# Attention block, 16 images on one core: batch loop written out, four small steps moved

## The chip, the core and the metric

The kernel runs on 1 core of one Trainium2 chip. The metric is the device time of one launch in microseconds (us). Before the change it is 3659.23 us, the median of 3 runs (3659.04 to 3661.16).

## What is computed

Input x has 16 images, 512 channels, 32x32 places (s = 1024). In float32:

```
xn  = groupnorm(x, 32 groups, eps 1e-5) * norm_g + norm_b
q, k, v = split(qkv_w @ xn + qkv_b, 3)            # 8 heads of 64 channels
w   = softmax((q * scale)^T (k * scale))          # 1024 x 1024 a head, scale = 64 ** -0.25
a   = w @ v                                       # by head, back to 512 x 1024
out = x + proj_w @ a + proj_b
```

## The kernel before

**Precision.** Every product but the turns is made from two float16 halves of each operand (hi and lo, the lo being what the cast left over), as three matmuls (hi hi, lo hi, hi lo) added up in PSUM. So each of q, k, v, attention and normalised x needs a hi (cast on DVE or ACT) and a lo (subtraction on POOL, or on DVE for the turned probabilities).

**Steps.** A batch (one image) is 64 steps, `t` = 0 to 63: 4 pairs of heads, 16 tiles each, a tile being 128 queries of one head. In step `t` the engines do: PE the scores of tile t+2 (L332), the turn of tile t's probabilities (L354, 16 transposes), then either a dense chunk (L268: a half of q, k or v of the next pair, or of the output projection, in an even step) or attention's matmuls (L342, in an odd step two blocks of keys, 12 matmuls); ACT the hi half of the turned tile (L498) and the exponential of tile t+2 (L487); DVE the row maximum of tile t+2 (L603) and then the lo half of the turned tile, in two pieces (L610). There are two buffers for scores, for probabilities and for turned tiles, so PE's turn of tile t+1 waits for DVE's two pieces of tile t (`pT_lo`), and these stand behind the maximum of tile t+2, which waits for PE's scores. What is written by hand besides is tied to step numbers: `dense_schedule` says in which step each chunk is made, `split_step` in which its halves are split, `STATS_STEPS`, `NORMALISE_STEPS`, `XN_HI_STEPS`, `X_STEPS` and `AFFINE_STEP` place the next batch's group norm.

**Normalisation's scale.** In step 25 PE sums the variances by group, POOL inverts the deviation (L798), and in step `AFFINE_STEP` DVE makes the scale and the shift by three tiny operations on 128x4 numbers that wait for each other (`gn_affine`, L595, L597, L599). The first that reads them is `normalise` in step 34.

**Exchange of queries and keys.** A head's matmuls run on one half of PE's rows; for the other half of the keys SyncE (SP) copies q and k to the other 64 partitions (`swap_q` L870, `swap_k` L877, two DMAs each), one step after the split of the chunk's second half. `swap_k` waits for POOL's lo of k (`qkv_lo`). It is issued in steps 10, 28, 40 and 60; the score tiles of the next pair begin in steps 14, 30, 46 and 62 and wait for it there (L370, L371).

**The reciprocals' bounce.** In step 8n+4 `spread_rows` waits until ACT has kept the turned row sums (`rows_kept`), writes 4 KB to DRAM (L910), waits until that has landed (L911), and reads it back broadcast over the partitions with two DMAs (L914). `scale_att` (L623) on DVE needs it in step 8n+8. SP is one in-order queue, so what stands behind the bounce waits for its landing too. In steps 28 and 60 both are due, and the bounce stands first:

```
if t % 8 == 4 and not (first and t < 8):
    spread_rows(b, t // 8 - 1)
```

**The loop.** On all five engines batches 0 and 15 are written out (they lack some chunks), and batches 1 to 14 are a loop of 14 rounds (`in_loop`, L258); a wait in the loop compares with a register that is worked out ahead of it, and a wait outside with a constant.

Of the kernel before, what the change touches and what calls it, by code (L numbers as in the profile page):

```python
# [43 lines left out]
XN_HI_STEPS = [42, 44, 45, 46, 48, 50, 51, 52]  # L44
X_STEPS = [0, 0, 0, 0, 4, 6, 8, 10, 12, 14, 16, 18, 43, 45, 46, 47]
X_BUFS = 4
AFFINE_STEP = 26

QKV = [("q", 0), ("k", 0), ("q", 1), ("k", 1), ("v", 0), ("v", 1)]  # L50
# [2 lines left out]
def begun(count):  # L53

    return not isinstance(count, int) or count > 0
# [17 lines left out]
def split_step(chunk):  # L73

    at, kind, _, part = chunk
    return at + 1 if (kind, part) == ("k", 1) else at + 2

def attention_block(nc, x, norm_g, norm_b, qkv_wT, qkv_b, proj_wT, proj_b, out):
    B, C, S = x.shape  # L80
# [20 lines left out]
    def dense_of(first, last):  # L101

        kept = [d for d in DENSE if not (first and d[1] == "p") and not (last and (d[1] == "g" or d[2] == 4))]
        return list(enumerate(kept))

    def dense_base(b):
        return FIRST_DENSE if is_batch(b, 0) else b * PER_BATCH
# [4 lines left out]
    with ExitStack() as ctx:  # L112
# [6 lines left out]
        def sem(name):  # L119
            return ctx.enter_context(nc.semaphore(name))  # L120
# [69 lines left out]
        const_ready = sem("const_ready")  # L190
# [61 lines left out]

        block = ctx.enter_context(nc.Block())

        def in_loop(engine, batch):

            batch(0, True, False)
            with engine.Fori(1, B - 1) as b:  # L258
                batch(b, False, False)
            batch(B - 1, False, True)  # L260

        @block.tensor
        def _(pe):
# [6 lines left out]
            def wait_bank_left(b, before):  # L271

                _, kind, pair, part = before
                if kind == "p":
                    pe.wait_ge(proj_biased, N_PROJ * b - N_PROJ + part + 1)
                elif kind == "g":
                    pe.wait_ge(gn_done, 20 * b + (33, 37)[part])
                else:
                    pe.wait_ge(qkv_full, 24 * b + 6 * pair + QKV.index((kind, part)) + 1)
# [42 lines left out]
            def score_tile(t):  # L322

                buf, head, q0 = t // NT % 2, t % 2, t % NT // 2 * P
                for j, (i, k) in enumerate(((0, 0), (1, 0), (0, 1))):
                    for bank in range(2):
                        rows = slice(bank * HD, (bank + 1) * HD)
                        if head == bank:
                            q, keys = q_nat, k_nat[rows, buf, k, bank * HALF:(bank + 1) * HALF]
                        else:  # L330
                            q, keys = q_swap, k_swap[rows, buf, k, :]
                        last = nc.tensor.matmul(scores[:, t % 2, bank * HALF:(bank + 1) * HALF],  # L332
                                                q[rows, buf, i, q0:q0 + P], keys, start=j == 0, stop=j == 2)
                last.then_inc(scores_ready, 1)
# [14 lines left out]
            def turn_tile(t):  # L349

                for s in range(ST):
                    for bank in range(2):
                        rows = slice(bank * HD, (bank + 1) * HD)
                        last = nc.tensor.transpose(turned[:, bank, s * HD:(s + 1) * HD],  # L354
                                                   probs[rows, t % 2, s * P:(s + 1) * P], ident[rows, rows])
                        if s == ST - 1:
                            last.then_inc(turned_ready, 1)

            def turn_rows():

                nc.tensor.transpose(dense[0:8, 0:P], recip[:, :], ident[:, :]).then_inc(rows_turned, 1)  # L361

            def batch(b, first, final):
                for t in range(TB):

                    pe.wait_ge(probs_ready, TB * b + t + 1)
                    if not (final and t + 2 >= TB):
                        if (t + 2) % NT == 0:
                            pair = (t + 2) // NT
                            pe.wait_ge(q_swapped, 32 * CT * b + 32 * (pair + 1))  # L370
                            pe.wait_ge(k_swapped, 32 * CT * b + 32 * (pair + 1))  # L371
                        score_tile(t + 2)

                    if begun(count := TB * b + t):

                        pe.wait_ge(const_ready, 1)
                        pe.wait_ge(pT_lo, count)
                    turn_tile(t)
                    for i, chunk in dense_of(first, final):  # L380
                        if chunk[0] == t:
                            if i == 0:
                                wait_bank_left(b - 1, BEFORE[-1])
                                if first:
                                    pe.wait_ge(w_ready, len(W_PARTS))
                            else:
                                wait_bank_left(b, dense_of(first, final)[i - 1][1])

                            rows = (t - 4) // 8
                            if not (first and rows < 1) and (i == 0 or dense_of(first, final)[i - 1][1][0] <= 8 * rows + 3):  # L390
                                pe.wait_ge(rows_kept, HB * b + rows)
                            dense_chunk(b, chunk, dense[:, :])
                    if not (first and t < 8):

                        dense_steps = [chunk[0] for _, chunk in dense_of(first, final)]
                        s = t % 8
                        if t // 2 * 2 in dense_steps:
                            blocks = [s - 1, s] if t % 2 else []
                        else:  # L400
                            blocks = [s]
                        if 0 in blocks:
                            pe.wait_ge(pT_lo, TB * b + (t - s))
                            if begun(count := HB * b + t // 8 - 1):
                                pe.wait_ge(att_scaled, count)
                            if t % NT >= 8:
                                pe.wait_ge(qkv_lo, 24 * b + 6 * (t // NT) + 6)
                        for block_of_keys in blocks:
                            attend(t, block_of_keys)
                        if t % 8 == 3:  # L410
                            pe.wait_ge(recip_ready, HB * b + t // 8)
                            wait_bank_left(b, [chunk for _, chunk in dense_of(first, final) if chunk[0] <= t][-1])
                            turn_rows()
# [9 lines left out]
            pe.wait_ge(k_swapped, 32)  # L423
            score_tile(0)
            score_tile(1)
            in_loop(pe, batch)

            pe.wait_ge(recip_ready, HB * B)
            wait_bank_left(B - 1, dense_of(False, True)[-1][1])
# [14 lines left out]
        def _(act):  # L444
# [56 lines left out]
            def keep_rows(b, half):  # L501

                act.wait_ge(rows_turned, HB * b + half + 1)
                nc.scalar.activation(recip_turned[:, :], dense[0:8, 0:P], ACT.Copy).then_inc(rows_kept, 1)  # L504
# [42 lines left out]
                    weights_hi(i + 1)  # L547
            exp_tile(0, 0)
            exp_tile(0, 1)
            in_loop(act, batch)  # L550
            keep_rows(B - 1, HB - 1)
            base = PER_BATCH * (B - 1) + len(dense_of(False, True))
            for part in range(N_PROJ):
# [4 lines left out]
        def _(dve):  # L558
# [118 lines left out]
            def batch(b, first, final):  # L677
                for t in range(TB):
# [38 lines left out]
                    for i, chunk in dense_of(first, final):  # L717
                        if chunk[0] == t and chunk[1] == "g":
                            (gn_mean, gn_variance)[chunk[3]](b, dense_base(b) + i)
                    if not final and t == AFFINE_STEP:  # L720
                        gn_affine(b)
# [27 lines left out]
                    weights_lo(i + 3)  # L749
            max_tile(0, 0)  # L750
            max_tile(0, 1)
            in_loop(dve, batch)
            scale_att(B - 1, HB - 2)
            invert_sums(B - 1, HB - 1)
            bias_att(B - 1, HB - 2)
# [7 lines left out]
        def _(pool):  # L763
# [72 lines left out]
                xn_split_lo(-1, n)  # L836
            for chunk in BEFORE[2:]:
                qkv_split_lo(-1, chunk)
            in_loop(pool, batch)
            att_split_lo(B - 1, HB - 2)  # L840
            att_split_lo(B - 1, HB - 1)
            for part in range(N_PROJ):
# [4 lines left out]
        def _(sp):  # L847
# [68 lines left out]

            def batch(b, first, final):
                for t in range(TB):
                    if t % 8 == 4 and not (first and t < 8):
                        spread_rows(b, t // 8 - 1)  # L920
                    for i, chunk in dense_of(first, final):
                        at, kind, pair, part = chunk
                        if kind in "qk" and part == 1 and split_step(chunk) + 1 == t:
                            (swap_q if kind == "q" else swap_k)(b, pair)
                        if at + 1 == t and kind == "p":
                            store(b, part)
                        if at - 1 == t and kind == "p":
                            load_residual(b, part)
                    if not final and t in X_STEPS:
                        for k in [k for k, s in enumerate(X_STEPS) if s == t]:  # L930
                            load_x(b, k)
                    if t == 53:
                        move_spare(b, first, final)
# [11 lines left out]
            swap_q(-1, 4)  # L945
            swap_k(-1, 4)
            sp.dma_start(w_proj_in, proj_wT.rearrange("(c p) o -> p c o", p=P)).then_inc(w_proj_loaded, 16)
            in_loop(sp, batch)
            spread_rows(B - 1, HB - 1)
            for part in range(2):  # L950
                load_residual(B, part)
# [36 lines left out]
```

## Time and profile before

| | us |
|---|---|
| median of 3 runs | 3659.23 |
| the profiled execution, its own time | 3660.54 |
| its span | 3658.6 |
| PE busy | 3522.5 (96%) |
| DVE busy | 2996.6 (82%) |
| ACT busy | 2668.5 (73%) |
| POOL busy | 929.8 (25%) |

A matmul's record overlaps the next one's (its end is modelled), so PE's busy share says that something is in flight, not that the array is full. Batches are about 224 us long, 64 steps of 2.8 us (odd) and 4 us (even, with a chunk).

### The profile page before, as it was taken

The numbers are of one execution on the slowest core, as the hardware profiler recorded it, in microseconds if no ns is written. First come the engines' busy times: TensorE is split into PE (matmuls) and PEld (weight loads), VectorE is DVE, ScalarE is ACT, GpSimd is POOL, SyncE is SP. The second block draws the span as 40 slices with busy tenths as digits, with TensorE's granted clock in tenths as the row PEclk, the third lists the DMA queues.
The fourth block names the chain that finished last, engine by engine and source line by source line (L and its number), as shares of the span: only waits on it lengthen the run. The fifth ranks groups of instructions, "written<-read, shape, count | busy, mean of one in ns | idle before, by whom it ended". The sixth has DMA issues, their size and how long they took to land.

```text
span 3658.6 us, 104078 instructions
## 1 busy us (share of the span) xinstructions
PE 3522.5 (96%) x39616; PEld 1969.1 (54%) x39616; DVE 2996.6 (82%) x4423; ACT 2668.5 (73%) x4873; POOL 929.8 (25%) x794
## 2 busy tenths in 40 slices
PE   6999999999999999999999999999999999999998
PEld 3555555555555555555555555555555555555554
DVE  7888888788887888878878888888878888888785
ACT  5777777777677776777767777777777777777775
POOL 3122322323222232222312223222232322223222
PEclk9999999999999999999999999999999999999999
DMA  3122221221212212122221212212122221222112
GB/s 107 37 56 66 70 77 39 68 76 59 85 31 72 73 59 86 38 73 65 65 83 46 76 51 75 73 55 73 48 80 65 62 84 36 73 73 63 51 31 84
DMA packets 186010, 236.43 MB, mean 65 GB/s; under 512 B 18560, under 2 KB 112768, under 8 KB 185472
## 3 DMA queue, kind: packets, MB, share of 16 engines
q1 hardware_dynamic: 185472, 229.20, 21.3%
q8 instruction: 345, 5.65, 0.6%
q14 instruction: 193, 1.58, 0.1%
HBM read 136.33 MB, written 34.08 MB: 47 GB/s over the span
## 4 chain that ended last, share of the span: by engine, by line
PE 84%; DVE 4%; DMA 3%; issue 3%; ACT 2%; SPq 2%; POOL 0%; DVEq 0%; ACTq 0%; POOLq 0%
PE dense L268 35%; PE scores L332 19%; PE att_acc L342 16%; PE turned L354 14%; DMA k_swap<-k_nat 2%; DVE pT L610 1%; DMA recip_dram<-recip_turned 1%; SPq L914 1%; ACT probs L487 1%; DVE neg_max L603 1%; SPq L877 1%; ACT pT L498 1%; PE dense L361 0%; DVE mean_scaled L597 0%; PE scores L268 0%
## 5 line engine op out<-in xcount | busy, mean ns | idle before, releaser
L603 DVE TENSOR_REDUCE neg_max<-scores 128x1 f32<-128x1024 f32 x1024 | 1251.6, 1222 | 565.0 <-PE scores L332 562.9
L498 ACT ACTIVATE pT<-turned 128x512 f16<-128x512 f32 x2048 | 1111.4, 595 | 583.0 <-PE turned L354 578.0
L610 DVE TENSOR_TENSOR pT<-turned,pT 128x512 f16<-128x512 f32 x2048 | 1308.6, 680 | 18.1 <-ACT pT L498 9.7
L487 ACT ACTIVATE probs<-scores,neg_max 128x1024 f32<-128x1024 f32 x1024 | 1144.3, 1117 | 30.9 <-DVE neg_max L603 28.4
L332 PE MATMUL scores<-k_nat,q_nat 64*128 64x512 f16 x3072 | 840.1, 380 | 58.2 <-DMA k_swap<-k_nat 29.4
L332 PE MATMUL scores<-k_swap,q_swap 64*128 64x512 f16 x3072 | 840.6, 381 | 0.0
L354 PEld LDWEIGHTS turned<-ident,probs 64*128 64x128 f32 x16384 | 658.1, 139 | 326.5 <-issue 218.0
L342 PE MATMUL att_acc<-pT,v_sb 128*64 128x512 f16 x6144 | 764.9, 384 | 0.0
L354 PE MATMUL turned<-ident,probs 64*128 64x64 f32 x16384 | 695.7, 224 | 47.6 <-DVE pT L610 45.1
L268 PE MATMUL dense<-xn,w_qkv 128*128 128x512 f16 x3048 | 717.0, 386 | 3.3 <-ACT recip_turned L504 3.0
L268 PEld LDWEIGHTS dense<-xn,w_qkv 128*128 128x128 f16 x3048 | 281.5, 99 | 333.0 <-issue 24.4
L342 PEld LDWEIGHTS att_acc<-pT,v_sb 128*64 128x64 f16 x6144 | 304.0, 109 | 243.0 <-issue 2.2
L775 POOL TENSOR_TENSOR v_sb<-qkv,v_sb 128x512 f16<-128x512 f32 x128 | 148.2, 1158 | 981.9 <-DVE v_sb L659 981.9
L332 PEld LDWEIGHTS scores<-k_nat,q_nat 64*128 64x128 f16 x3072 | 210.8, 94 | 293.3 <-issue 214.7
L268 PE MATMUL dense<-w_qkv,xn 128*128 128x128 f16 x6096 | 362.4, 219 | 0.0
L268 PEld LDWEIGHTS dense<-w_qkv,xn 128*128 128x128 f16 x6096 | 340.8, 98 | 8.5
L268 PE MATMUL dense<-att,w_proj 128*128 128x512 f16 x1488 | 342.7, 380 | 0.0
L332 PEld LDWEIGHTS scores<-k_swap,q_swap 64*128 64x128 f16 x3072 | 210.3, 94 | 236.7 <-ACT probs L487 145.4
L775 POOL TENSOR_TENSOR q_nat<-qkv,q_nat 128x512 f16<-128x512 f32 x128 | 156.9, 1225 | 640.6 <-DVE q_nat L659 640.6
L775 POOL TENSOR_TENSOR k_nat<-qkv,k_nat 128x512 f16<-128x512 f32 x128 | 155.4, 1214 | 570.4 <-DVE k_nat L659 570.4
L792 POOL TENSOR_TENSOR out_sb<-out_sb,resid 128x512 f32<-128x512 f32 x128 | 162.4, 1269 | 377.1 <-ACT out_sb L456 375.4
L268 PEld LDWEIGHTS dense<-att,w_proj 128*128 128x128 f16 x1488 | 135.8, 98 | 155.4
(65 smaller groups left out, 1716.6 us busy)
## 6 DMA issues: line engine op xcount, KB each, us to landing
x_in<-x SPq DMA_DIRECT2D x240, 256.0 KB, 3.1
q_swap<-q_nat SPq DMA_DIRECT2D x128, 256.0 KB, 3.4
recip_rows<-recip_dram SPq DMA_DIRECT2D x256, 128.0 KB, 3.0
resid<-x SPq DMA_DIRECT2D x128, 256.0 KB, 3.1
out<-out_sb SPq DMA_DIRECT2D x128, 256.0 KB, 2.4
k_swap<-k_nat SPq DMA_DIRECT2D x128, 128.0 KB, 2.4
att<-att_spare SPq DMA_DIRECT2D x32, 256.0 KB, 3.0
pT<-qkv_wT SPq DMA_DIRECT2D x3, 768.0 KB, 7.3
```

Source lines behind the costliest of these rows:

```text
L268: last = nc.tensor.matmul(dst, w(i), r(k), start=n == 0 and j == 0, stop=n == count - 1 and j == 2)
L332: last = nc.tensor.matmul(scores[:, t % 2, bank * HALF:(bank + 1) * HALF], q[rows, buf, i, q0:q0 + P], keys, start=j == 0, stop=j == 2)
L342: last = nc.tensor.matmul(att_acc[head * HD:(head + 1) * HD, :], v_sb[:, buf, s, i, head * HD:(head + 1) * HD], pT[:, half % 2, k, s, head ...
L354: last = nc.tensor.transpose(turned[:, bank, s * HD:(s + 1) * HD], probs[rows, t % 2, s * P:(s + 1) * P], ident[rows, rows])
L487: nc.scalar.activation(probs[:, t % 2, :], scores[:, t % 2, :], ACT.Exp, bias=neg_max[:, t % 4:t % 4 + 1], accum_out=row_sum[:, t // 8 % 2 ...
L498: nc.scalar.activation(pT[:, t // 8 % 2, 0, :, t % 2, q0:q0 + HD], turned[:, bank, :].rearrange("p (s q) -> p s q", q=HD), ACT.Copy).then_ ...
L603: nc.vector.tensor_reduce(neg_max[:, t % 4:t % 4 + 1], scores[:, t % 2, :], AX.X, ALU.max, negate=True).then_inc(max_ready, 1)
L610: split = nc.vector.tensor_tensor(part[1], turned[:, bank, :].rearrange("p (s q) -> p s q", q=HD), part[0], ALU.subtract)
L775: nc.gpsimd.tensor_tensor(lo, full, hi, ALU.subtract).then_inc(qkv_lo, 1)
L792: nc.gpsimd.tensor_tensor(out_sb[:, part % 2, :], out_sb[:, part % 2, :], resid[:, part % 2, :], ALU.add)\
L877: sp.dma_start(k_swap[others, pair % 2, :, :], k_nat[rows, pair % 2, :, keys]).then_inc(k_swapped, 16)
L914: sp.dma_start(recip_rows[head * HD:(head + 1) * HD, :].rearrange("p (q c) -> p q c", c=P), by_head[head].partition_broadcast(HD)).then_in ...
```

## The change

- `in_loop` becomes `in_order`: all 16 batches are written out on each engine, batch numbers are Python integers, and every wait compares with a constant.
- The wait for `const_ready` ahead of each turn goes (one such wait at PE's start stays).
- `AFFINE_STEP` is 30 where it was 26.
- In SP's batch the exchange of q and k is issued ahead of `spread_rows` of the same step, by a loop over the chunks of its own. Only in steps 28 and 60 do both fall together, so only there does an order change.

```
-AFFINE_STEP = 26
+AFFINE_STEP = 30
...
-        def in_loop(engine, batch):
-
-            batch(0, True, False)
-            with engine.Fori(1, B - 1) as b:
-                batch(b, False, False)
-            batch(B - 1, False, True)
+        def in_order(batch):
+
+            for b in range(B):
+                batch(b, b == 0, b == B - 1)
...
                     if begun(count := TB * b + t):
-
-                        pe.wait_ge(const_ready, 1)
                         pe.wait_ge(pT_lo, count)
...
             def batch(b, first, final):
                 for t in range(TB):
+                    for i, chunk in dense_of(first, final):
+                        at, kind, pair, part = chunk
+                        if kind in "qk" and part == 1 and split_step(chunk) + 1 == t:
+                            (swap_q if kind == "q" else swap_k)(b, pair)
                     if t % 8 == 4 and not (first and t < 8):
                         spread_rows(b, t // 8 - 1)
                     for i, chunk in dense_of(first, final):
                         at, kind, pair, part = chunk
-                        if kind in "qk" and part == 1 and split_step(chunk) + 1 == t:
-                            (swap_q if kind == "q" else swap_k)(b, pair)
                         if at + 1 == t and kind == "p":
                             store(b, part)
```

How the order moves, at the three places. First PE, from the turn of step 63 to the first chunk of the next batch (inside the loop before, between two written-out batches after; the lines are 2 lower after). Before, the round's end:

```order
L354 MATMUL turned<-ident,probs 128x64 [waits pT_lo,const_ready]
L354 MATMUL turned<-ident,probs 128x64 x15
L342 MATMUL att_acc<-pT,v_sb 64x512 x12
L258 REGISTER_ALU
L258 COMPARE_AND_BRANCH
```

After, the same place between batches 1 and 2:

```order
L352 MATMUL turned<-ident,probs 128x64 [waits pT_lo]
L352 MATMUL turned<-ident,probs 128x64 x15
L340 MATMUL att_acc<-pT,v_sb 64x512 x12
L330 MATMUL scores<-k_nat,q_nat 128x512 [waits probs_ready]
L330 MATMUL scores<-k_swap,q_swap 128x512
```

The branch and its register operation are gone on PE, as on the other four engines; the scores of the next batch's step 0 follow directly.

Second SP, steps 59 to 60 (q_swap of step 59, then the bounce and k_swap of step 60). Before:

```order
L870 DMA q_swap<-q_nat 64x2048 [waits qkv_lo]
L870 DMA q_swap<-q_nat 64x2048
L910 DMA recip_dram<-recip_turned 8x128 [waits rows_kept]
L911 REGISTER_ALU
L914 DMA recip_rows<-recip_dram 64x4x128 [waits rows_out]
L914 DMA recip_rows<-recip_dram 64x4x128
L873 REGISTER_ALU
L877 DMA k_swap<-k_nat 64x2x512 [waits qkv_lo]
L877 DMA k_swap<-k_nat 64x2x512
```

After:

```order
L866 DMA q_swap<-q_nat 64x2048 [waits qkv_lo]
L866 DMA q_swap<-q_nat 64x2048
L873 DMA k_swap<-k_nat 64x2x512 [waits qkv_lo]
L873 DMA k_swap<-k_nat 64x2x512
L906 DMA recip_dram<-recip_turned 8x128 [waits rows_kept]
L910 DMA recip_rows<-recip_dram 64x4x128 [waits rows_out]
L910 DMA recip_rows<-recip_dram 64x4x128
```

The two k_swap DMAs, with their wait for POOL's lo of k, now stand ahead of the bounce's three DMAs and two waits.

Third DVE, where `gn_affine` stands. Before, at the end of step 26:

```order
L640 CAST att_spare<-att 128x512 [waits att_moved]
L645 REGISTER_ALU
L659 CAST q_nat<-qkv 128x512 [waits scores_ready,qkv_full]
L594 REGISTER_ALU
L595 TENSOR_TENSOR xn_scale<-rstd,g_sb 128x4 [waits rstd_ready]
L596 REGISTER_ALU
L597 TENSOR_TENSOR mean_scaled<-g_mean,xn_scale 128x4 [waits gn_done]
L598 REGISTER_ALU
L599 TENSOR_TENSOR xn_shift<-b_sb,mean_scaled 128x4 [waits gn_done]
```

After, in step 30:

```order
L599 TENSOR_REDUCE neg_max<-scores 128x1 [waits scores_ready]
L606 TENSOR_TENSOR pT<-turned,pT 128x8x64 [waits pT_hi] x2
L655 CAST v_sb<-qkv 128x4x128 [waits att_done,qkv_full]
L591 TENSOR_TENSOR xn_scale<-rstd,g_sb 128x4 [waits rstd_ready]
L593 TENSOR_TENSOR mean_scaled<-g_mean,xn_scale 128x4 [waits gn_done]
L595 TENSOR_TENSOR xn_shift<-b_sb,mean_scaled 128x4 [waits gn_done]
```

The three operations move from behind two casts (attention's and q's) to behind one (v's), four steps later.

## Rows read from the trace of the kernel before

**Rows 1.** The page's part 4, the chain that ended last, by engine

```profile
PE 84%; DVE 4%; DMA 3%; issue 3%; ACT 2%; SPq 2%; POOL 0%; DVEq 0%; ACTq 0%; POOLq 0%
```

**Rows 2.** Waits, whole run: engine, line <- releaser: total us, times, longest

```profile
PE turned L354 <- DVE pT L610: 45.1, 47, 2.6
...
PE scores L332 <- DMA k_swap<-k_nat: 29.4, 29, 2.9
...
PE scores L332 <- issue: 27.3, 13, 2.4
```

**Rows 3.** Timeline (start, length, what, [idle before <-releaser]), batch 0's last turn

```profile
267.79 0.66 PE L354 MATMUL turned<-ident,probs 64*128 64x64 f32 x16
...
270.56 0.65 PE L354 MATMUL turned<-ident,probs 64*128 64x64 f32 x14
```

**Rows 4.** Timeline of PE, the first scores behind batch 2's end

```profile
719.29 0.38 PE L332 MATMUL scores<-k_nat,q_nat 64*128 64x512 f16 x1 [2.02 <-issue]
```

**Rows 5.** PE, batch 3's end, and the turns of batch 4's steps 0, 1

```profile
943.62 0.38 PE L332 MATMUL scores<-k_nat,q_nat 64*128 64x512 f16 x1 [2.33 <-issue]
...
944.28 0.96 PE L354 MATMUL turned<-ident,probs 64*128 64x64 f32 x16
...
949.81 0.66 PE L354 MATMUL turned<-ident,probs 64*128 64x64 f32 x16
```

**Rows 6.** Window in it: length, PE, PEld, DVE, ACT, POOL busy, clock, DMA, GB/s

```profile
944.50:947.50 3.00, 3.00 (x21) 1.44 (x19) 2.96 (x5) 2.15 (x4) 0.00 (x0) 0.50 0.04 11
```

**Rows 7.** Timeline, all engines, batch 2's steps 60 to 62 and the next scale

```profile
702.92 0.29 SPq L910 DMA_DIRECT2D recip_dram<-recip_turned  x1
...
702.93 1.16 POOL L775 TENSOR_TENSOR k_nat<-qkv,k_nat 128x512 f16<-128x512 f32 x1 [1.39 <-DVE k_nat L659]
...
704.81 1.93 SPq L914 DMA_DIRECT2D recip_rows<-recip_dram  x2
...
706.86 1.25 SPq L877 DMA_DIRECT2D k_swap<-k_nat  x2
...
710.49 0.37 PE L332 MATMUL scores<-k_nat,q_nat 64*128 64x512 f16 x1 [1.62 <-DMA k_swap<-k_nat]
...
720.30 0.69 DVE L623 TENSOR_TENSOR att<-att_acc,recip_rows 128x512 f32<-128x512 f32 x1 [2.48 <-issue]
```

**Rows 8.** The tile recip_rows, whole run: its DMAs

```profile
DMA to landing us min/median/max: 2.8/3.0/4.1
```

**Rows 9.** Timeline of SP and PE, steps 28 to 30 of batch 2

```profile
595.66 2.23 SPq L877 DMA_DIRECT2D k_swap<-k_nat  x2
...
599.75 0.37 PE L332 MATMUL scores<-k_nat,q_nat 64*128 64x512 f16 x1 [0.65 <-DMA k_swap<-k_nat]
```

**Rows 10.** Timeline of POOL, DVE and PE, steps 26 to 28 of batch 3

```profile
812.39 1.16 POOL L775 TENSOR_TENSOR q_nat<-qkv,q_nat 128x512 f16<-128x512 f32 x1 [2.56 <-DVE q_nat L659]
...
812.42 1.16 DVE L597 TENSOR_TENSOR mean_scaled<-g_mean,xn_scale 128x4 f32<-128x4 f32 x1
...
812.96 0.66 PE L354 MATMUL turned<-ident,probs 64*128 64x64 f32 x16
...
813.61 1.08 DVE L599 TENSOR_TENSOR xn_shift<-b_sb,mean_scaled 128x4 f32<-128x4 f32 x1
...
817.16 0.71 PE L354 MATMUL turned<-ident,probs 64*128 64x64 f32 x16 [1.17 <-DVE pT L610]
```

**Rows 11.** Timeline of PE, turns of steps 27 and 28, batch 15

```profile
3506.15 0.66 PE L354 MATMUL turned<-ident,probs 64*128 64x64 f32 x16
...
3509.02 0.66 PE L354 MATMUL turned<-ident,probs 64*128 64x64 f32 x16
```

**Rows 12.** Timeline of POOL and DVE, step 30 of batch 3

```profile
827.57 1.16 POOL L775 TENSOR_TENSOR v_sb<-qkv,v_sb 128x512 f16<-128x512 f32 x1 [8.98 <-DVE v_sb L659]
...
828.77 1.23 DVE L603 TENSOR_REDUCE neg_max<-scores 128x1 f32<-128x1024 f32 x1 [1.28 <-PE scores L332]
```

**Rows 13.** The page's part 3, queue q8: packets, MB, share of 16 engines

```profile
q8 instruction: 345, 5.65, 0.6%
```

More of the change, by code:

```diff
@@ L425, in _ @@
             score_tile(1)
-            in_loop(pe, batch)
+            in_order(batch)
             pe.wait_ge(recip_ready, HB * B)
@@ L549, in _ @@
             exp_tile(0, 1)
-            in_loop(act, batch)
+            in_order(batch)
             keep_rows(B - 1, HB - 1)
@@ L751, in _ @@
             max_tile(0, 1)
-            in_loop(dve, batch)
+            in_order(batch)
             scale_att(B - 1, HB - 2)
@@ L838, in _ @@
                 qkv_split_lo(-1, chunk)
-            in_loop(pool, batch)
+            in_order(batch)
             att_split_lo(B - 1, HB - 2)
@@ L947, in _ @@
             sp.dma_start(w_proj_in, proj_wT.rearrange("(c p) o -> p c o", p=P)).then_inc(w_proj_loaded, 16)
-            in_loop(sp, batch)
+            in_order(batch)
             spread_rows(B - 1, HB - 1)
```

## The prediction

> **What bounds the kernel now.** I read the page's chain first: 84% of the span is PE's own work, 4% DVE, 3% DMA, 3% "issue" [rows 1]. So PE is the bound, and what can be won is the time in which its stream stands still. The list of waits names the stops [rows 2]: 45.1 us in which a turn waited for DVE's lo half, 29.4 us in which scores waited for the exchanged keys, 27.3 us in which scores waited for nothing that the profile shows. Then I went through PE's timeline with the time from the start of one step's turn to the next turn as the step's length: 2.77 us for step 63 of batch 0 [rows 3]. Over batches 1 to 14 nearly every step has one length in all batches, within 0.02 us: 2.77 to 2.98 in an odd step, 3.94 to 4.25 in an even one. Five steps stand out, and the change touches what stands at each:
>
> - Step 63, the loop's end: scores come after 2.02 us of idle time at the end of batch 2 [rows 4], after none at the end of batch 0 [rows 3].
> - Step 0: 949.81 - 944.28 = 5.53 us in batch 4 [rows 5], 3.95 to 4.00 in the other seven.
> - Steps 61 and 29: the wait for k_swap, 1.62 and 0.65 us in those shown [rows 7, 9].
> - Step 27: 817.16 - 812.96 = 4.20 us, its next turn 1.17 us late for DVE [rows 10].
>
> **Part 1, the loop.** PE's wait on "issue" comes 13 times, 27.3 us [rows 2], once for each jump back in a loop of 14 rounds, 1.9 to 2.4 us each. The entry from batch 0 into the loop and the exit to batch 15, where the code simply goes on, have a step 63 of 2.77 us [rows 3]. So the stop belongs to the jump, not to the work around a batch's end. Written out, there is no jump: 13 x 2.08 = **27 us** gone.
>
> The Trainium skill (Advanced Engine Details and Errata, Control Flow Timing) puts a compare-and-branch at about 108 ns; by that the sum would hold 13 x 0.108 = 1.4 us here in place of 27, and the rest of the stop would have another cause. The trace's 2.08 us speak against it. They go with another page of the Trainium skill (Runtime: NRT & Kernel Launch, Instruction fetch mechanics): a taken branch to code outside the fetched window waits until that code has been fetched.
>
> **Part 2, the clock behind the loop's end.** In 944.5 to 947.5, at the start of batch 4, the granted clock is 0.50 of full speed, which is 1.2 GHz [rows 6]. Before it fell PE had stood still 1.55 us in step 61 and 2.33 us in step 63 [rows 5]. Eight batches (2 and 4 to 10) have it, with a step 0 of 5.27 to 5.64 us, 44.4 in sum: 44.4 - 8 x 3.95 = **12.8 us**. With both stops gone nothing in these batches idles PE for over about 0.3 us, so I take all of it. Bounds: 0, if something else lowers the clock, and 12.8.
>
> **Part 3, k_swap ahead of the bounce.** In step 60 POOL ends k's lo at 702.93 + 1.16 = 704.09. SP is still waiting for the bounce's landing, then issues the broadcast, and k_swap only at 706.86; the scores that want it start at 710.49 after 1.62 us of wait, so they were due at 708.87 [rows 7]. From issue to scores that is 3.63 us; over the 28 such cases it is 3.1 to 4.1, the longest 599.75 - 595.66 = 4.09 [rows 9]. Issued at 704.1, k_swap is there at 707.7, at the latest 708.2: at least 0.7 us ahead. In step 28 it is the same (lo of k ends 1.43 us after the step's turn, scores are due 6.2 after it: 1.43 + 4.09 = 5.5). One of the 29 waits, 2.9 us, is ahead of batch 0 and stays; the others hold 26.5 us [rows 2], of which about 0.05 each is covered anyway by the turn's own wait behind: **25 us**. Late next is DVE's lo half, in a step of 2.77 us, the base that I count from.
>
> Moved behind it is the bounce. Its write waits until k_swap's two issues are out, 704.1 + 1.25 = 705.4, so 2.4 us later than now; then come 1.9 us to its landing, 1.9 for the broadcast's issue [rows 7], and at most 4.1 for its landing [rows 8]: 713.3. DVE's scale wants it from 720.30 - 2.48 = 717.8 [rows 7], or 716.2 once the stop of step 61 is gone. Three us are left, so it costs nothing; without them, DVE and then PE would stop for what the bounce is late. Behind the bounce SP has only the four x loads of step 0, wanted in step 2.
>
> **Part 4, gn_affine in step 30.** In step 26 it meets POOL. mean_scaled starts at 812.42 and takes 1.16 us, until POOL's lo of q ends at 812.39 + 1.16; xn_shift takes 1.08, beside POOL's next operation [rows 10]. These are 128x4 numbers, and the same two take 0.16 each ahead of batch 0, where POOL is idle. So step 27 is 4.2 us in batches 0 to 14; batch 15, with the same casts but no gn_affine, has 3509.02 - 3506.15 = 2.87 [rows 11], and a step 26 that is 0.07 longer. Gain 15 x (1.34 - 0.07) = 19 us. In step 30 one operation of POOL is near, v's lo, 827.57 to 828.73 [rows 12]. By the same pattern mean_scaled is held until 828.75, xn_shift takes 0.16, and the next maximum, now at 828.77 [rows 12], starts about 0.15 us later. An odd step is as long as DVE's chain, so PE loses that, 15 x 0.15 = 2 us. Net **17 us**. Bounds of the price in step 30: nothing, and the 1.34 us of step 27, 20 us in all; mine is near the lower, since one operation of POOL is there and not two.
>
> **Part 5, at nothing.** Constants for registers: batches 0 and 15 have them already and share the loop's step lengths (steps 23, 36 and 42: 2.77, 3.94, 4.09 in each), so the registers' work lies under waits and matmuls. The wait for const_ready stands ahead of pT_lo's, which ends later wherever PE waits for it; where it doesn't wait, turn follows scores without a gap. Batch 0's slow start and batch 15's tail stay.
>
> **Sum.** 27 + 12.8 + 25 + 17 = 82 us. The profiled execution took 3660.5 us, 1.3 above the median: 3578.7, and 3577.4 against the median. I say **3578 us**.
>
> **Rivals.** About 0.2% (7 us) is what a measurement of this kernel can tell from no change.
>
> - **Something shows behind what goes (0.17).** The three operations cost as much in step 30 as in step 26 (+18), as an odd step leaves DVE no slack; or the clock still falls behind a short stop (+13). Against: one operation of POOL, not two [rows 12]. 3585 to 3598, the middle 3591.
> - **k_swap is still late (0.08).** SP's issue, or the q exchange ahead of it, eats the 0.7 us; at worst all 25 us come back, 3603. Against: 4.09 is the longest of 28 [rows 9].
> - **The stop at a batch's end isn't the jump (0.05).** Then writing it out doesn't do what it is for, and 27 + 13 us stay: 3618. This is what the 108 ns of the Trainium skill's Control Flow Timing would lead to. Against: two batch ends without a jump, and without a stop.
> - **Slower: PE starves for instructions (0.03).** Queue q8 moves 5.65 MB of instructions in 345 packets [rows 13], by its size PE's. If PE stood still at the packets' borders once its code is new all the time, 82 / 345 = 0.24 us each would eat the gain, and at 0.4 us the kernel takes 3578 + 138 = 3716. Forty stops at the jump's 2.08 us would do the same. Against: a round of the loop is over 20 packets long, and no step inside one carries such a stop, nor do the written-out batches.
>
> **Numbers.** My forecast has 0.67: 3571 to 3585, for the unknown price in step 30 and for batch 0's start, where the clock is low too and may come back sooner or later. The range that holds 8 in 10 reaches on into the first two rivals: **3569 to 3603**. Faster by over 0.2%: 0.97, all but the last rival; slower 0.02 and within 0.2% 0.01, by how often PE would stop in it.
>
> **What would show it.** Right: PE's waits without the 13 on "issue"; k_swap named once, with 2.9 us; turns waiting for DVE some 17 us less in total; a granted clock of 1.00 from 100 us on; mean_scaled still near 1.1 us, but xn_shift 0.16. Wrong: a new releaser of PE's scores in step 30 or 62, DVE's scale waiting for recip_rows, a step 31 of over 3 us, a first chunk at half the clock, or "issue" ahead of PE's work at even distances.

## The result, and the profile after

The changed kernel takes 3542.86 us, the median of 4 runs (3539.97 to 3544.49), against 3660.19 (3659.04 to 3661.67) before on the same chip: a ratio of 0.9678, 95% interval 0.9662 to 0.9695. It is 117 us faster. The forecast was 82 us faster, 3578, with 3569 to 3603 as its range, so the time lies 26 us below the range.

The first page's busy times and the chain that ended last, of the changed kernel:

```profile
span 3540.5 us, 92870 instructions
...
PE 3482.4 (98%) x39616; PEld 1951.2 (55%) x39616; DVE 2976.3 (84%) x4423; ACT 2669.1 (75%) x4873; POOL 929.2 (26%) x794
...
q8 instruction: 311, 5.10, 0.6%
...
PE 96%; DVE 2%; ACT 0%; issue 0%; POOL 0%; DMA 0%; POOLq 0%; SPq 0%; DVEq 0%
```

PE's own work is 96% of the chain where it was 84% [rows 1]. The queue that carries instructions moved 311 packets where it moved 345 [rows 13]. Most of that difference is the jumps': l_two_a_round below runs nearly as many instructions as the kernel before (104001 against 104078) with 7 jumps fewer, and moves 331, two packets fewer a jump. By that the 13 jumps make 26 of the 34 packets, an estimate; another 4 go with the wait for const_ready (315 packets in c1_const_back).

The list of waits of the changed kernel, PE's rows (us in total, times, longest):

```profile
PE turned L352 <- DVE pT L606: 26.3, 31, 2.6
...
PE scores L330 <- DMA k_swap<-k_nat: 2.8, 1, 2.8
```

PE's row on "issue" is gone (27.3 us, 13 times before), k_swap's is down to the one ahead of batch 0, and the turn's wait for DVE from 45.1 to 26.3 us [rows 2]. SP and POOL in step 60 of batch 2, where [rows 7] were:

```profile
683.26 1.16 POOL L771 TENSOR_TENSOR k_nat<-qkv,k_nat 128x512 f16<-128x512 f32 x1 [1.35 <-DVE k_nat L655]
684.45 1.28 SPq L873 DMA_DIRECT2D k_swap<-k_nat  x2
685.77 0.50 SPq L906 DMA_DIRECT2D recip_dram<-recip_turned  x1
687.59 1.25 SPq L910 DMA_DIRECT2D recip_rows<-recip_dram  x2
...
689.13 0.39 PE L330 MATMUL scores<-k_nat,q_nat 64*128 64x512 f16 x1
```

k_swap is issued 0.03 us after POOL's lo of k ends, and the scores that want it start 4.7 us later with no idle time. PE's turns of steps 61, 62, 63 and the next batch's step 0, at the end of batch 2:

```profile
687.13 0.66 PE L352 MATMUL turned<-ident,probs 64*128 64x64 f32 x16
689.81 0.72 PE L352 MATMUL turned<-ident,probs 64*128 64x64 f32 x16
693.90 0.66 PE L352 MATMUL turned<-ident,probs 64*128 64x64 f32 x16
696.59 0.71 PE L352 MATMUL turned<-ident,probs 64*128 64x64 f32 x16
```

Step 61 is 689.81 - 687.13 = 2.68 us, step 63 2.69. Both are a little shorter than the 2.77 that the forecast counted from. That little is the miss: every odd step that ends on DVE's lo half is 0.09 us shorter, in batches 0 and 15 too. Over the run, by step lengths (118 us in all):

| place | us gained | forecast |
|---|---|---|
| step 63, the jump's stop | 27.0 | 27 |
| step 0 of batches 1 to 14, the clock | 12.1 | 12.8 |
| steps 61 and 29, less what came back in 62 and 30 | 23.9 | 25 |
| steps 27 and 28, less step 31 | 20.4 | 17 |
| 0.09 in 342 steps (30.9), batch 0's slow start and other small ones | 34.5 | 0 |

The last row is the step lengths of the changed kernel with the wait for const_ready put back (c1_const_back below) less its own; the rows above it are the kernel before less that one.

### The profile page after: what moved, and what is told of

Same layout as the page of the kernel before. It is cut to its first block, busy times and chain, and to the rows that moved or that the text cites. A ratio compares the mean times of both kernels' runs of the same rounds, so it can differ in the third digit from the quotient of the medians.

```text
span 3540.5 us, 92870 instructions
## 1 busy us (share of the span) xinstructions
PE 3482.4 (98%) x39616; PEld 1951.2 (55%) x39616; DVE 2976.3 (84%) x4423; ACT 2669.1 (75%) x4873; POOL 929.2 (26%) x794
## 4 chain that ended last, share of the span: by engine, by line
PE 96%; DVE 2%; ACT 0%; issue 0%; POOL 0%; DMA 0%; POOLq 0%; SPq 0%; DVEq 0%
PE dense L266 39%; PE scores L330 21%; PE att_acc L340 20%; PE turned L352 15%; DVE pT L606 1%; PE dense L359 1%; DVE neg_max L599 1%; PE scores L266 0%; PE dense L287 0%; ACT pT L494 0%; POOL xn L776 0%; DVE stats L565 0%; DVE w_qkv L726 0%; DMA pT<-x 0%; DMA k_swap<-k_nat 0%
## 5 line engine op out<-in xcount | busy, mean ns | idle before, releaser
L352 PEld LDWEIGHTS turned<-ident,probs 64*128 64x128 f32 x16384 | 644.9, 139 | 295.1 <-DVE pT L606 165.0
L352 PE MATMUL turned<-ident,probs 64*128 64x64 f32 x16384 | 695.5, 225 | 26.3 <-DVE pT L606 26.3
L266 PE MATMUL dense<-xn,w_qkv 128*128 128x512 f16 x3048 | 703.7, 381 | 1.4
```

What stands on the lines that cost most here:

```text
L266: last = nc.tensor.matmul(dst, w(i), r(k), start=n == 0 and j == 0, stop=n == count - 1 and j == 2)
```

## The experiments

Times are medians, ratios are to the kernel before on the same chip, which ran at 3651 to 3663 us in these comparisons; sums of step lengths come from the profiled executions. The kernel before varies by itself: one execution took 3646 us at a mean granted clock of 0.995, another 3667 at 0.990. So a difference of some 10 us between two changes is read from the steps and not from the ratios.

### The 34 us that the forecast lacked

**c1_const_back**, on the changed kernel:

```
+                        pe.wait_ge(const_ready, 1)
                         pe.wait_ge(pT_lo, count)
```

> The changed kernel with the wait for const_ready put back ahead of each turn. Theory A: the removed wait is the 34 us that the forecast missed, because in the built program the turn's own matmul carries the long fulfilled const_ready while pT_lo is waited for by an instruction of its own ahead of it, so that one more dispatch stands behind the late release: an odd step goes from 2.68 back to 2.77 us and the time from 3543 to 3571-3578. Theory B: the constants in place of registers gave the 34 us: no change, 3543. Theory C: the exchange or the moved scale shifted the engines' phase: no change either.

3575.25 us, ratio 0.9756 (0.974 to 0.9772). Theory A holds, and B and C fall: one wait that had been fulfilled since the first microseconds is worth 32 us. With it put back, the kernel takes what the forecast said, 3571 to 3585.

**c2_order_of_waits**, on the changed kernel:

```
                         pe.wait_ge(pT_lo, count)
+                        pe.wait_ge(const_ready, 1)
```

> The changed kernel with both waits, but pT_lo written first and const_ready second, by which the matmul itself carries pT_lo and the instruction ahead of it const_ready. Theory A (it matters which wait stands last in the queue): as the changed kernel, 3543, odd steps 2.68. Rival D (any further wait instruction costs PE 0.09 us a step): as with the wait put back, 3571-3578, odd steps 2.77.

3544.56 us, ratio 0.9672 (0.9656 to 0.9688), the changed kernel's. The same two waits in the other order cost nothing, so rival D falls. Timelines of PE and DVE in step 23 of batch 3, first c1_const_back, then c2_order_of_waits, then the changed kernel:

```profile
783.60 0.66 PE L352 MATMUL turned<-ident,probs 64*128 64x64 f32 x16
...
784.95 1.28 DVE L607 TENSOR_TENSOR pT<-turned,pT 128x512 f16<-128x512 f32 x2
...
786.37 0.71 PE L352 MATMUL turned<-ident,probs 64*128 64x64 f32 x16
```

```profile
777.86 0.66 PE L352 MATMUL turned<-ident,probs 64*128 64x64 f32 x16
...
779.21 1.28 DVE L607 TENSOR_TENSOR pT<-turned,pT 128x512 f16<-128x512 f32 x2
...
780.54 0.65 PE L352 MATMUL turned<-ident,probs 64*128 64x64 f32 x14
```

```profile
775.45 0.65 PE L352 MATMUL turned<-ident,probs 64*128 64x64 f32 x16
...
776.80 1.28 DVE L606 TENSOR_TENSOR pT<-turned,pT 128x512 f16<-128x512 f32 x2
...
778.13 0.65 PE L352 MATMUL turned<-ident,probs 64*128 64x64 f32 x14
```

DVE starts its lo half 1.35 us after the turn in all three and takes 1.28. The next turn starts 786.37 - 786.23 = 0.14 us after DVE's end in the first, 0.05 in the second and third. The only difference is the release. The order in which the built program keeps the waits shows why; of c1_const_back and of c2_order_of_waits:

```order
L352 MATMUL turned<-ident,probs 128x64 [waits pT_lo,const_ready]
```

```order
L352 MATMUL turned<-ident,probs 128x64 [waits const_ready,pT_lo]
```

The wait that stands last here is the one that the matmul carries; the others are an instruction of their own ahead of it. As the code was written, with pT_lo second, the building turned them round: the late wait became the separate instruction, and the matmul, with a wait for a constant, was dispatched only after it. The instruction is in c1_const_back's trace, once a turn (the line in the code is that of the wait for pT_lo; ns min/median/max):

```profile
L375 PEldq EVENT_SEMAPHORE  x1023: 51/51/51, 49.1 to 3538.1; - x171
```

In the step above it starts at 786.27, 0.04 us behind DVE's end, and the matmul 0.1 us behind that. The Trainium skill (Perfetto Trace Analysis, Identifying Dependency Chains) says that instructions which wait on several engines may have EventSemaphore instructions with the further waits inserted ahead of them, and this trace agrees. The runs add the price, 0.09 us, and that it is paid where the late wait is on the instruction ahead and not where it is on the matmul itself.

**c3_three_waits**, on the changed kernel:

```
+                        pe.wait_ge(const_ready, 1)
+                        pe.wait_ge(w_ready, 1)
                         pe.wait_ge(pT_lo, count)
```

> The changed kernel with const_ready and w_ready (both long fulfilled) waited for ahead of pT_lo; in the built order pT_lo comes first, then w_ready, then the matmul with const_ready. Theory A: two dispatches stand behind the late release, odd steps near 2.77 + 0.09 = 2.86 us, time 3600-3612. If the price is for the first only: as with one, 3571-3578. Theory B: 3543.

3576.82 us, ratio 0.9759 (0.9743 to 0.9776), odd steps 2.77: no more than with one extra wait. In the built program one semaphore instruction holds both pT_lo and w_ready, where the expectation had counted two, so one dispatch stands behind the release as in c1_const_back. What a second separate instruction would cost wasn't measured.

### The jump and the clock

**w_written_only**, on the kernel before: `in_loop` replaced by `in_order` and nothing else.

> The kernel before with all batches written out and nothing else changed (const_ready stays, affine in step 26, bounce ahead of the exchange). Theory A: the jump's 27 us go and up to 13 us for the clock behind it: 3620-3633, odd steps still 2.77. Theory B (constants shorten the waits on PE): odd steps 2.68, and 3590 or less. If the stop at a batch's end isn't the jump: 3660.

3628.22 us, ratio 0.9898 (0.9881 to 0.9914). Step 63 is 2.77 us and step 0 4.00 in all of batches 1 to 14; the odd steps keep their 2.77, so the constants alone shorten nothing that PE waits for. By step lengths the writing out gave 27.0 us in step 63 and 12.1 in step 0, but 31 us in all, since 7.6 went back in steps 29, 30, 61 and 62. There scores still wait for k_swap, and behind two of these waits, of 2.9 us in batch 8 and 2.2 in batch 15, the clock fell (a chunk step of 5.34 and 5.59 us), with no jump near. Other steps moved by a few us both ways (step 52 -2.2, steps 5, 13 and 17 together +2.8).

**l_two_a_round**, on the kernel before:

```
-            with engine.Fori(1, B - 1) as b:
+            with engine.Fori(0, (B - 2) // 2) as n:
+                b = 2 * n + 1
                 batch(b, False, False)
+                batch(b + 1, False, False)
```

> The kernel before with two batches written out in a round of the loop, 7 rounds in place of 14: 6 jumps back in place of 13. Part 1 (the stop belongs to the jump): 6 waits on issue of about 2.1 us, and slow clock behind at most 6 of them, 27 x 7/13 = 15 us and some 5 for the clock: 3638-3646. If the stop belongs to a batch's end: 13 waits as before, 3660.

3637.4 us, ratio 0.9959 (0.9945 to 0.9972), a gain of 15 us by the ratio; the time is 1 us under what was expected. Step 63 is long at the ends of batches 2, 4, 6, 8, 10 and 12 (4.48 to 5.63 us) and 2.77 at all others: 6 jumps, 6 stops, 2.1 us each. The stop belongs to the jump. Behind two of the six the clock falls (a step 0 of 4.95 and 4.87 us). The profile puts only 4 of the six down to "issue" and two to ACT's probabilities, so that row counts less than there is.

What PE does in the stop stands in the record of its branch, here of the kernel before (ns min/median/max):

```profile
L258 PEldq COMPARE_BRANCH  x14: 76/3662/3990, 489.6 to 3411.3; - x14
```

The 13 that jump last 3.49 to 3.99 us, the one that goes on 0.076 us. That is more than the stop, since PE's matmuls issued earlier run on for 1.8 us of it (in batch 1 the branch starts at 489.63 and the last of them ends at 491.40). Behind each jump the instruction queue q8 starts one packet of 16 KB, 0.9 to 1.2 us after the branch's start, and ends it 1.4 to 1.6 us before PE resumes. The stop is as long as this packet makes it: 1.88 to 1.89 us where the packet takes 1.01 to 1.14, 2.37 to 2.39 where it takes 1.59 to 1.60. So the stop holds a fetch of code. What fills the 1.4 us and more between its end and PE's start isn't shown.

**p_exchange_only**, on the kernel before: SP's batch as changed and nothing else.

> The kernel before with the exchange of queries and keys ahead of the bounce and nothing else changed (loop, const_ready and step 26 stay). Forecast's part 3: the 28 waits for k_swap go, 25 us, and steps 61 and 29 are 2.77 in all batches; the jump's 13 stops stay at 2.1 us. If the clock falls for the two stops together (step 61 and step 63), step 0 is 3.95 in all batches and another 13 us go: 3622-3625. If the jump's stop alone lowers it: 3635. Rival: a new wait takes k_swap's place: 3655-3660.

3647.07 us, ratio 0.9966 (0.9954 to 0.9978). No case that was written down fits: steps 61 and 29 are 2.77 as forecast, yet only 12 us are gained. PE's waits show where the rest went:

```profile
PE scores L332 <- issue: 37.9, 13, 3.8
...
PE scores L332 <- DMA k_swap<-k_nat: 2.9, 1, 2.9
```

The jump's 13 stops grew from 27.3 to 37.9 us. Of the 25 us that steps 61 and 29 gave, 11 came back in step 63.

**p_affine_only**, on the kernel before: `AFFINE_STEP = 30` and nothing else.

> The kernel before with AFFINE_STEP 30 and nothing else changed. Forecast's part 4: step 27 falls from 4.2 to 2.87, but k_swap is waited for in step 29 then as in batch 15 (3.78 us there), since the bounce is still ahead of it: 20 us come and up to 15 x 0.7 go back, 3645-3655. If the wait in step 29 doesn't grow: 3640.

3652.36 us, ratio 0.998 (0.9968 to 0.9992), as expected. Step 27 falls to 2.86, and step 29 grows from 3.08 to 4.15 on average:

```profile
PE scores L332 <- DMA k_swap<-k_nat: 40.6, 30, 2.8
PE turned L354 <- DVE pT L610: 27.7, 33, 2.6
```

DVE's row lost 17.4 us and k_swap's took 11.2 of them.

**p_both_in_loop**: both edits, loop and const_ready kept.

> The kernel before with AFFINE_STEP 30 and the exchange ahead of the bounce, but with the loop and const_ready kept. 25 + 20 us gone, and the clock's 12 if it takes both stops: 3602-3617. Against the changed kernel with const_ready put back this leaves the loop alone: 27 us, or 39 with the clock.

3628.48 us, ratio 0.992 (0.9904 to 0.9937): 29 us by the ratio, where the two alone make 12 + 7 = 19. Expected were 43 or more. The jump's stops are long here too, 36.8 us, and step 0 is 4.71 to 6.20 us in nine batches. So no wait in step 61 is needed for the clock to fall; the jump's stop alone does it. In p_exchange_only, behind the longest stop, windows at the end of batch 1 show when (columns as in [rows 6]):

```profile
488.00:489.00 1.00, 0.00 (x0) 0.00 (x0) 0.54 (x1) 0.79 (x2) 0.00 (x0) 1.00 0.16 16
489.00:490.00 1.00, 0.00 (x0) 0.00 (x0) 0.00 (x0) 0.00 (x0) 0.00 (x0) 1.00 0.00 0
490.00:491.00 1.00, 0.00 (x0) 0.00 (x0) 0.00 (x0) 0.00 (x0) 0.00 (x0) 0.55 0.00 0
491.00:492.00 1.00, 0.21 (x2) 0.14 (x4) 0.16 (x1) 0.00 (x0) 0.00 (x0) 0.50 0.00 0
```

```profile
q14 instruction: 3, 0.02, 4.2%
q8 instruction: 1, 0.02, 3.1%
```

3.1% of 16 engines over 4.39 us is one packet of 2.2 us on q8, until 489.6; the last of q14, the second queue that carries instructions, ends at 490.5.

**l_gated_loads**, on p_both_in_loop: SP holds the four x loads of step 0 until PE has resumed.

```
+                    if t == 0 and not first and not final:
+                        sp.wait_ge(scores_ready, TB * b + 3)
                     if not final and t in X_STEPS:
```

> The kernel with the loop, AFFINE_STEP 30 and the exchange ahead of the bounce (p_both_in_loop), and besides SP holds the four x loads of step 0 of each looped batch until PE has made the scores of that step, so that they lie behind the jump. Theory E: the jump's stop grew from 2.1 to 2.8 us when the exchange was moved, because the bounce and the x loads, 1 MB, moved to just ahead of it and its fetch meets them: the stop is 2.0 us again or less, 9 us or more of PE's wait on issue go (36.8 to 28 or less), time 3615-3620. If the stop's length has another cause: still 2.8 us on average, 3628.

3615.61 us, ratio 0.9896 (0.9877 to 0.9916). The time is the one that theory E gave, but partly by luck: the kernel before took 3651 us beside it and 3658 beside p_both_in_loop, and by the ratios the gain is 9 us, with intervals that overlap. The stops decide it:

```profile
PE scores L332 <- issue: 24.9, 12, 2.3
```

Step 63 is 39.7 us over its 2.77 in p_both_in_loop, summed over the 13 jumps, and 27.4 here. So the x loads just ahead of the jump made its stop longer. The packets of code show where: q8's at the jump takes 1.3 us on average here and in the kernel before, and over 1.6 in p_both_in_loop; the longest of q14's takes 0.6 and 0.7 us on average against 1.3. Why they are slow stays open, since the loads have all but landed when they start (at 487.46 in the windows above).

### The exchange and the scale, in the changed kernel

**a_bounce_first**, on the changed kernel: SP's batch as before.

> The changed kernel with the bounce again ahead of the exchange. Part 3: without the moved scale's stop in front, steps 29 and 61 lose about 1.2 and 1.3 us each, as p_affine_only and w_written_only show them: 3543 + 15 x 1.3 + 16 x 1.2 = 3580, between 3568 and 3585. If the exchange was worth only what it gained in the loop (12 us): 3555.

3586.84 us, ratio 0.9824 (0.9803 to 0.9845), 2 us over the expected range and 44 over the changed kernel's; the profiled execution's span is 40 us longer than that kernel's. Steps 29 and 61 sum to 63.5 and 61.5 us against 42.9 and 43.2: 39 us. So the exchange ahead of the bounce is worth about 40 us in the end, and was worth 24 against the kernel before only because the scale's stop in step 27 hid part of step 29's.

**a_affine26**, on the changed kernel: `AFFINE_STEP = 26`.

> The changed kernel with AFFINE_STEP 26. Part 4: step 27 is 4.2 us again, steps 28 and 31 give back 0.06 each: 3543 + 15 x 1.28 = 3562.

3565.47 us, ratio 0.976 (0.9743 to 0.9779). Step 27 is 4.11 in batches 0 to 14 against 2.87: 18.6 us of the 19 expected. The time is 22.6 us above the changed kernel's; the rest lies in steps that gn_affine doesn't touch (steps 8 and 52, 1.6 us each).

**a_affine28**, on the changed kernel: `AFFINE_STEP = 28`.

> The changed kernel with AFFINE_STEP 28. POOL does nothing at the end of step 28, so if mean_scaled's 1.16 us are a wait for POOL's operation on the shared way, it takes 0.16 us here and xn_shift too, and step 31 falls from 2.74 to 2.68 while no other grows: 3542, a gain of 1 us at most. If the three operations are slow by themselves where they stand behind DVE's other work (1.1 us each): step 29 grows by 1 us or more, 3555-3563.

3541.88 us, ratio 0.968 (0.9664 to 0.9696), the same as the changed kernel. The operations themselves, ns min/median/max, first in the kernel before, then the changed one, then this:

```profile
L597 DVE TENSOR_TENSOR mean_scaled<-g_mean,xn_scale x16: 161/1156/1161, 14.5 to 3284.1; 128x4 f32<-128x4 f32 x16
...
L599 DVE TENSOR_TENSOR xn_shift<-b_sb,mean_scaled x16: 161/1081/1082, 14.7 to 3285.3; 128x4 f32<-128x4 f32 x16
```

```profile
L593 DVE TENSOR_TENSOR mean_scaled<-g_mean,xn_scale x16: 163/1144/1149, 14.2 to 3187.0; 128x4 f32<-128x4 f32 x16
...
L595 DVE TENSOR_TENSOR xn_shift<-b_sb,mean_scaled x16: 161/163/164, 14.4 to 3188.2; 128x4 f32<-128x4 f32 x16
```

```profile
L593 DVE TENSOR_TENSOR mean_scaled<-g_mean,xn_scale x16: 161/161/164, 14.7 to 3181.2; 128x4 f32<-128x4 f32 x16
...
L595 DVE TENSOR_TENSOR xn_shift<-b_sb,mean_scaled x16: 161/163/164, 14.8 to 3181.4; 128x4 f32<-128x4 f32 x16
```

Beside two operations of POOL both are held, beside one only the first, beside none neither. The same operation on the same 128x4 numbers takes 0.16 or 1.16 us, so its size doesn't set the time. Step 31 falls from 2.74 to 2.68 as expected, 0.8 us in all, which no run can tell.

## Why the prediction was right or wrong

- **Part 1, the jump: right.** 27.0 us of 27, and the number of stops follows the number of jumps. The rival by which the stop has another cause falls with the branch's record: 3.5 to 4.0 us where it jumps, 0.076 where it doesn't, with a packet of code behind each jump, as the forecast had it.
- **Part 2, the clock: the size was right, 12.1 of 12.8, the ground partly wrong.** It took the waits of steps 61 and 63 together as the cause. The jump's stop alone lowers the clock: in p_both_in_loop and l_gated_loads, without a wait in step 61, it falls in nine batches each. So does a wait for k_swap alone, in w_written_only and once in a_bounce_first (2.23 us, in step 29 of batch 10). That the size fits is in part luck, since the same 13 jumps came with 8 falls in the kernel before and 5 in p_affine_only. In the changed kernel both kinds of stop are gone.
- **Part 3, the exchange: right against the kernel before,** 23.9 of 25, and the bounce, 2.4 us later in the forecast, made nobody wait: DVE's scale has no row for recip_rows. Steps 30 and 62 went from 4.05 to 4.09 us and gave back 1.2 in all, which the forecast hadn't counted. That the worth depends on the loop and on the scale (12 us alone, 40 in the end) wasn't foreseen.
- **Part 4, the scale: right in its way, 20.4 of 17.** The three operations cost 0.06 us in step 31 and not 0.15, and the chunk steps beside it took nothing back.
- **Part 5, the wait for const_ready: this step failed.** It says that the wait "stands ahead of pT_lo's, which ends later wherever PE waits for it", and puts it at nothing. That is the order in the source. In the built program the order is the other way round, and the excerpt shown ahead of the forecast had it, `[waits pT_lo,const_ready]`: the late wait on an instruction of its own, the fulfilled one on the matmul. It cost 0.09 us in each of the 342 steps that end on DVE's lo half, 31 us by the steps and 32 by the medians. The forecast saw that batches 0 and 15 share the loop's step lengths and concluded that waits cost nothing; what it showed is only that registers cost nothing, since these batches have the const_ready wait too. The rest of part 5, constants for registers, was right.
- **The rivals.** None came about. The starving of PE for instructions didn't show: no "issue" row of PE's matmuls is left, and the packets on q8 went down. The low end of the range was taken from the spread of costs that were known and had no place for a gain from an edit priced at nothing: a bound for part 5, some gain a turn, would have reached further down.

## What to carry to other kernels

Where an instruction waits for several semaphores, look in the built program at which of them it carries itself; the one that comes last in time belongs there, and a wait that is always fulfilled is not free if it pushes the late one off. What one stop is worth can't be read from its own row when a second stop stands behind it: the exchange was worth 12, 24 or 40 us depending on which neighbours were still there, so price an edit in the company in which it will run. A round of this loop cost PE 2.1 us for its jump, and more where loads were issued just ahead of it; as the stop lowered TensorE's clock too, writing the loop out, or putting two rounds into one, paid twice.

## What the hardware showed that was not expected

- The same two waits cost 0.09 us a step in one order and nothing in the other; one separate semaphore instruction can hold two waits at the price of one.
- The jump's stop is no constant: 2.1 us on average, and 3.8 us where four 256 KB loads were issued 5.7 to 3.9 us before it (p_exchange_only, batch 1), with a packet of code of 2.2 us where the kernel before has 1.0 to 1.6.
- The clock fell to 0.50 behind stops of PE of 1.9 to 2.3 us with no other stop near (l_gated_loads, nine of 13 jumps).
- DVE operations on 128x4 numbers with two SBUF inputs take 0.16 us alone and up to 1.16 beside POOL's subtraction on 128x512; DVE's maximum over a PSUM tile keeps its 1.23 us beside the same operation (702.97 us, beside k's lo of [rows 7]).
